# Expert product 3 in the bank of the centring, the choices' weights brought to their bank by ScalarE and VectorE, another order of loads and work, and the last quarters normalised by VectorE

## The chip, the cores and the metric

The kernel runs on one core of one Trainium2 chip. The metric is the time of one execution on the device in microseconds (us), the median over runs; lower is better.

## What is computed

Two blocks, each behind a layer norm and added to its input. The first sends every token through the two experts that its row of indices names, with weights; the second is a gated feed-forward network with integer weights.

```python
def _L0_xattn_ref(x, weights, ensembles, proj_in, proj_out):      # 8 experts, 128 -> 256 -> 128
    h = jax.nn.relu(jnp.einsum('edi,bsi->bsed', proj_in, x))
    o = jnp.einsum('eid,bsed->bsei', proj_out, h)
    onehot = jax.nn.one_hot(ensembles, E, dtype=x.dtype)
    gate = jnp.einsum('bks,bkse->bse', weights, onehot)
    return jnp.einsum('bsei,bse->bsi', o, gate)
...
    gate = jnp.einsum('bsd,hd->bsh', x, wg)                        # 128 -> 384 -> 128
    up = jnp.einsum('bsd,hd->bsh', x, wu)
    h = jax.nn.silu(gate) * up
    return jnp.einsum('bsh,dh->bsd', h, wd)
x = x + _L0_xattn_ref(_layernorm(x), ctx_512, itok, proj_in, proj_out)
x = x + _L0_ffn_ref(_layernorm(x), w_gate, w_up, w_down)
```

x has 16 x 64 = 1024 tokens of 128 features; each token has 64 weights and 64 indices of experts from 0 to 7.

## The kernel before

Features lie on the 128 partitions, tokens along the free axis: two halves of 512 tokens (`half`), in the feed-forward part four quarters of 256 (`quarter`). Every product is made of three matmuls: each operand is split into a rounded high part (`nh`, `hh`, `weh`, `fh`) and the rest (`nl`, `hl`, `wel`, `fl`), and high x high, low weight x high and high weight x low are summed in PSUM (`by_hi`, `by_lo`).

**Expert part.** `STEPS` is 16 (two halves x 8 experts), with `CH` = 2 chunks of the hidden size each, so m runs over 32 chunks. For chunk m TensorE makes `first_product(m)` into the bank `hid[m % 3]`; ScalarE takes the rectified high part to `hh` (`hi_hidden`), VectorE the rest to `hl` (`lo_hidden`, which frees the bank); `second_product(m)`, issued three chunks later (`LAG`), sums into `outp[n % 2]`. The gate of expert n is a matmul of ones with a mask: VectorE's `mask(n)` compares `ids` with n and multiplies by the choices' weights, which lie in the bank `chl_ps`; ScalarE copies the gate out (`gate_copy`), VectorE multiplies (`apply_gate`) and GpSimd adds to `acc` (`accumulate`). The weights come to `chl_ps` by one matmul with the identity per half (`show_choices`, in chunks 3 and 17): rows 0 to 63 are the high part, rows 64 to 127 the low part, made by `hi_routing` and `lo_routing`. Expert weights arrive by DMA and are split too: ScalarE writes `weh` (`hi_expert`), GpSimd `wel` (`lo_part`, `lo_expert`). The first half begins with a centred x (`centre_x`, in the banks `tr_ps` and `gate_ps`) and has its rstd multiplied in afterwards (`spread_rstd`, `rescale_sum`, `add_x`); the second is normalised from `x_tok` by `normalise` on ScalarE and turned by `turn_norm`. The second norm begins with `turn_y`.

**Feed-forward part.** For k from 0 to 11, `gate_up(k)` makes six matmuls of 256 columns, ScalarE `silu(k)`, VectorE `multiply(k)`, ScalarE `hi_prod(k)`, GpSimd or VectorE `lo_prod(k)`, and `down(k)` three matmuls. The last two quarters' norm is made meanwhile: `turn_y`, `layernorm_stats` on VectorE, `reciprocal_root` on GpSimd, the shift on VectorE, `normalise` on ScalarE, `turn_norm` on TensorE, and from there `hi_norm` and `lo_norm`.

Each engine works through its own list in program order; what stands behind a waiting instruction waits too. The lists are written out by hand in the blocks of the five engines, and semaphores join them. SyncE issues nearly all loads, in one list.

Of the kernel before, what the change touches and what calls it, by code (L numbers as in the profile page):

```python
# [5 lines left out]
def xattn_ffn_program(  # L6
# [34 lines left out]
    P = 128  # L41
# [13 lines left out]
    SPARE = (M - CH) % HB  # L55
# [14 lines left out]
    MASK_BY_POOL = E  # L70
    WARM = 6
# [4 lines left out]
    with ExitStack() as ctx:  # L76
# [19 lines left out]
        ident_r = sb("ident_r", [P, P], f32r)  # L96
# [63 lines left out]
        norm_act_ready = sem("norm_act_ready")  # L160
        nh_ready = sem("nh_ready")
# [8 lines left out]
        ident_rounded = sem("ident_rounded")  # L170
# [43 lines left out]
        def lo_count(e, i):  # L214

            return 1 + e + 2 * i if e < 2 else 2 * e + 1 + i
# [19 lines left out]
        def turned_tile(g, i):  # L236
            b = i - GROUPS[g].start
            return group_bank(g)[:, b * P:(b + 1) * P]

# [15 lines left out]
        def _(sp):  # L255
# [43 lines left out]
        def _(pool):  # L299
            def lo_part(e, i):  # L300
# [3 lines left out]
                                        ALU.subtract).then_inc(w_lo, 1)  # L304

# [104 lines left out]
            for k in BY_POOL:  # L410
                if k in (0, 1):
                    reciprocal_root(LN2 + 1 + k)
# [5 lines left out]
        def _(act):  # L418
# [48 lines left out]
            def hi_hidden(m):  # L467
# [3 lines left out]
                nc.scalar.activation(hh[:, m % HR, :], hid[m % HB][:, :], ACT.Relu).then_inc(hh_ready, 1)  # L471
# [26 lines left out]
            act.wait_ge(ident_ready, 1)  # L498
            nc.scalar.activation(ident_r[:, :], ident[:, :], ACT.Copy).then_inc(ident_rounded, 1)
            hi_second_expert(1)  # L500
            for m in range(M):
                n = m // CH

                if m == 14:
# [4 lines left out]
                if 9 <= m < 9 + TPH:  # L509
                    normalise(0, m - 9)  # L510
                if 26 <= m < 26 + TPH:
                    normalise(LN2, m - 26)
                if m % CH:
                    if E - 1 <= n < E + 2:
                        float_ffn(n + 1 - E)
                    if n == 1:
                        hi_expert(4)
# [500 lines left out]
```

## Time and profile before

| | us |
|---|---|
| median of 3 runs | 76.55 (76.36 to 76.56) |
| profiled execution, its own time | 75.83 |
| span of its trace | 74.0 |
| TensorE busy | 69.7 |
| VectorE busy | 59.6 |
| ScalarE busy | 50.6 |
| GpSimd busy | 51.6 |

The span runs from the first to the last instruction of the trace; the 1.83 us that the execution took beyond it lie around the program. The granted clock of TensorE was 1.00 of full speed in every stretch. Busy times of TensorE come from modelled ends of pipelined matmuls: the pace is read from one start to the next.

### The profile page before, as it was taken

To read this page: it belongs to the slowest core of one execution; us is meant where nothing else is said; L and a number is where in the kernel's file an instruction comes from. 1 tells how busy PE (TensorE), PEld (TensorE's weight loads), DVE (VectorE), ACT (ScalarE), POOL (GpSimd) and SP (SyncE) were. 2 spreads that over 40 slices of the span, in tenths; PEclk is the share of its full clock that TensorE was granted. 3 is DMA by queue.
4 is the path that set the end of the run, shared out by engine and by line. 5 is a ranking of instruction groups with operands and counts; after the bars stand their busy time and mean duration, and the time that the engine had idled before them with its cause. 6 is when DMAs were issued, how large, how long until landed. Compare 5 with 4: busy or idle time off the path is not lost.

```text
span 74.0 us, 1264 instructions
## 1 busy us (share of the span) xinstructions
PE 69.7 (94%) x365; PEld 58.3 (79%) x365; DVE 59.6 (81%) x136; ACT 50.6 (68%) x110; POOL 51.6 (70%) x58
## 2 busy tenths in 40 slices
PE   2999899999999999999999999999999999999960
PEld 2778478878887888888887888788889997999940
DVE  0039899999999999966669999799989797487770
ACT  1637948986997685967865374598853649899810
POOL 5337959359994758999959447949975489577800
DMA  0899999960000000000000000000000000000224
GB/s 8 266 340 257 280 371 372 414 261 17 0 0 0 0 4 13 0 0 0 0 0 0 0 0 9 0 0 4 0 0 0 0 0 0 0 9 0 71 71 142
DMA packets 3462, 5.38 MB, mean 73 GB/s; under 512 B 384, under 2 KB 1664, under 8 KB 3456
## 3 DMA queue, kind: packets, MB, share of 16 engines
q1 hardware_dynamic: 3168, 5.05, 19.9%
q10 hardware_dynamic: 288, 0.26, 1.1%
q8 instruction: 3, 0.05, 0.3%
q14 instruction: 3, 0.02, 0.1%
HBM read 4.78 MB, written 0.52 MB: 72 GB/s over the span
## 4 chain that ended last, share of the span: by engine, by line
PE 85%; DMA 5%; SPq 2%; DVE 2%; ACT 1%; issue 1%
PE hid L810 13%; PE hid L814 12%; PE hid L811 12%; PE outp L814 12%; PE outp L810 12%; PE outp L811 11%; DMA we<-w_experts 5%; PE gate_ps L806 5%; PE tr_ps L766 2%; PE chl_ps L810 1%; PE chl_ps L814 1%; SPq L274 1%; PE tr_ps L783 1%; PE chl_ps L811 1%; DVE hl L624 1%; ACT hh L471 1%
## 5 line engine op out<-in xcount | busy, mean ns | idle before, releaser
L471 ACT ACTIVATE hh<-hid 128x512 fp32r<-128x512 f32 x32 | 19.1, 599 | 8.3 <-PE hid L814 7.7
L624 DVE SCALAR_TENSOR_TENSOR hl<-hid,hh 128x512 fp32r<-128x512 f32 x32 | 21.7, 681 | 1.8 <-ACT hh L471 1.8
L356 POOL TENSOR_TENSOR acc<-acc,gated 128x512 f32<-128x512 f32 (+1 forms) x14 | 17.4, 1244 | 6.6 <-DVE gated L635 6.2
L810 PE MATMUL hid<-nh,weh 128*128 128x512 f32 x30 | 12.3, 409 | 0.4 <-DVE hl L624 0.4
L814 PE MATMUL outp<-hl,weh 128*128 128x512 f32 (+1 forms) x32 | 12.3, 384 | 0.0
L810 PE MATMUL outp<-hh,weh 128*128 128x512 f32 (+1 forms) x32 | 12.3, 383 | 0.0
L811 PE MATMUL outp<-hh,wel 128*128 128x512 f32 (+1 forms) x32 | 12.3, 383 | 0.0
L814 PE MATMUL hid<-nl,weh 128*128 128x512 f32 x30 | 11.7, 391 | 0.0
L811 PE MATMUL hid<-nh,wel 128*128 128x512 f32 x30 | 11.7, 390 | 0.0
L635 DVE TENSOR_TENSOR gated<-outp,gbc 128x512 f32<-128x512 f32 (+1 forms) x15 | 10.0, 665 | 0.8 <-PE outp L814 0.7
L465 ACT ACTIVATE gbc<-gate_ps 128x512 f32<-128x512 f32 x16 | 9.5, 595 | 1.0 <-PE gate_ps L806 1.0
L617 DVE SCALAR_TENSOR_TENSOR msk<-ids,chl_ps 128x512 fp32r<-128x512 int32 x15 | 10.2, 678 | 0.0
L308 POOL TENSOR_TENSOR wel<-we,weh 128x512 fp32r<-128x512 f32 x6 | 8.3, 1377 | 0.9 <-ACT weh L421 0.8
L341 POOL TENSOR_TENSOR rstd<-veps,neg_half 128x4 f32<-128x4 f32 (+1 forms) x5 | 4.5, 896 | 4.5 <-DVE veps L574 4.4
L810 PEld LDWEIGHTS hid<-nh,weh 128*128 128x128 f32 x30 | 5.6, 188 | 2.2 <-DVE hl L624 0.8
L364 POOL TENSOR_TENSOR fl<-prod,fh 128x256 fp32r<-128x256 f32 x8 | 5.8, 737 | 2.2 <-ACT fh L482 2.1
L811 PEld LDWEIGHTS outp<-hh,wel 128*128 128x128 f32 x32 | 6.0, 188 | 1.3
L814 PEld LDWEIGHTS outp<-hl,weh 128*128 128x128 f32 x32 | 6.0, 188 | 1.2
L810 PEld LDWEIGHTS outp<-hh,weh 128*128 128x128 f32 x32 | 6.0, 188 | 1.2
L814 PEld LDWEIGHTS hid<-nl,weh 128*128 128x128 f32 x30 | 5.6, 188 | 1.2
L811 PEld LDWEIGHTS hid<-nh,wel 128*128 128x128 f32 x30 | 5.7, 188 | 0.8
L806 PE MATMUL gate_ps<-msk,ones 128*128 128x512 f32 x16 | 6.3, 394 | 0.0
(110 smaller groups left out, 149.6 us busy)
## 6 DMA issues: line engine op xcount, KB each, us to landing
we<-w_experts SPq DMA_DIRECT2D x6, 256.0 KB, 6.8
wf<-w_ffn SPq DMA_DIRECT2D x1, 576.0 KB, 8.1
cw<-ctx_kt SPq DMA_DIRECT2D x2, 256.0 KB, 5.7
ids<-ids_kt SPq DMA_DIRECT2D x2, 256.0 KB, 6.3
xt<-x_tok SPq DMA_DIRECT2D x2, 256.0 KB, 6.6
out_feat<-res SPq DMA_DIRECT2D x4, 128.0 KB, 1.7
we<-w_experts ACTq DMA_DIRECT2D x2, 128.0 KB, 3.3
xf<-x_feat SPq DMA_DIRECT2D x2, 128.0 KB, 3.0
```

The lines of the kernel that those rows point to most:

```text
L308: nc.gpsimd.tensor_tensor(wel[:, e, :], we[:, e, :], weh[:, e, :].bitcast(f32), ALU.subtract).then_inc(w_lo, 2)
L356: nc.gpsimd.tensor_tensor(a, before, gated[:, n % 2, c], ALU.add).then_inc(acc_done, 1)
L364: nc.gpsimd.tensor_tensor(fl[:, k, :], prod[:, k % PR, :], fh[:, k, :].bitcast(f32), ALU.subtract).then_inc(fl_pool_ready, 1)
L465: nc.scalar.activation(gbc[:, n % 2, :], gate_ps[:, :], ACT.Copy).then_inc(gbc_ready, 1)
L471: nc.scalar.activation(hh[:, m % HR, :], hid[m % HB][:, :], ACT.Relu).then_inc(hh_ready, 1)
L617: nc.vector.scalar_tensor_tensor(out=msk[:, n % MR, :], in0=half(ids, h), scalar=float(n % E), in1=chl_ps[:, :], op0=ALU.is_equal, op1=ALU ...
L624: nc.vector.scalar_tensor_tensor(out=hl[:, m % HR, :], in0=hid[m % HB][:, :], scalar=0.0, in1=hh[:, m % HR, :].bitcast(f32), op0=ALU.max, ...
L635: nc.vector.tensor_tensor(dst, step_sum(n, c), gbc[:, n % 2, c], ALU.mult).then_inc(gated_ready, 1)
L806: nc.tensor.matmul(gate_ps[:, :], ones[:, :], msk[:, n % MR, :], start=True, stop=True).then_inc(gate_done, 1)
L810: nc.tensor.matmul(dst, wh, xh, start=start, stop=False)
L811: nc.tensor.matmul(dst, wl, xh, start=False, stop=False)
L814: return nc.tensor.matmul(dst, wh, xl, start=False, stop=stop)
```

## The change

- **Bank of product 3.** `first_product(3)` writes `tr_ps`, free once the centred x is read, so chunk m above 3 takes `hid[(m - 1) % 3]` (`hid_bank`), and the products 4 to 6 wait for the `hl` of four chunks earlier, the later ones of three. `SPARE` follows.
- **Weights of the choices.** The two identity matmuls and the copy `ident_r` go. ScalarE's `show_choices(h)` writes the bank `chl_ps`: for the first half the high rows 0 to 63 straight from `cw`, and VectorE's `lo_routing` writes the low rows 64 to 127 there; for the second half ScalarE copies all rows from `chl`. VectorE rounds rows 64 to 127 only.
- **Loads.** The second part of expert 1 comes ahead of the choices' weights, expert 3 ahead of the indices.
- **Order.** GpSimd splits expert 0 whole before expert 1, and expert 2 in two instructions (`lo_expert_in_two`); its first `reciprocal_root` stands behind expert 5. `HI_AT` and `MASK_AT` place ScalarE's `hi_expert` and VectorE's first masks; the gate of expert 0 comes a chunk later. Statistics and `turn_norm(0)` move by up to six chunks. In chunk 8 `second_product(5)` precedes `first_product(8)`.
- **Last quarters.** VectorE's `normalise_tiles` takes the place of the shift and of ScalarE's `normalise`. GpSimd does `lo_prod(0)` ahead of the `reciprocal_root`s, both turns and three `gate_up` stand earlier, and ScalarE's list there is rewritten.

```diff
@@ sync: loads
             load_part(0, 1)
+            load_part(1, 1)
             load_weights_of_choices(0)
-            load_part(1, 1)
             load_expert(2)
+            load_expert(3)
             load_choices(0)
-            load_expert(3)
@@ gpsimd
-            for i in range(2):
-                lo_part(0, i)
-                lo_part(1, i)
-            for e in range(2, 5):
+            lo_part(0, 0)
+            lo_part(0, 1)
+            lo_part(1, 0)
+            lo_part(1, 1)
+            lo_expert_in_two(2)
+            for e in range(3, 5):
                 lo_expert(e)
-            reciprocal_root(0)
             for n in range(1, STEPS - 1):
                 if n + 4 < E:
                     lo_expert(n + 4)
+                if n == 1:
+                    reciprocal_root(0)
...
-            for k in BY_POOL:
-                if k in (0, 1):
-                    reciprocal_root(LN2 + 1 + k)
+            lo_prod(0)
+            for k in range(2):
+                reciprocal_root(LN2 + 1 + k)
+            for k in BY_POOL[1:]:
                 lo_prod(k)
@@ scalar
+            def show_choices(h):
+                if h == 0:
+                    act.wait_ge(cw_in[0], 16)
+                    src, rows = cw, slice(0, P // 2)
+                else:
+                    act.wait_ge(chl_ready, HALVES)
+                    act.wait_ge(mask_ready, E)
+                    src, rows = chl, slice(0, P)
+                nc.scalar.activation(chl_ps[rows, :], half(src, h)[rows, :], ACT.Copy).then_inc(chl_shown, 1)
...
-            act.wait_ge(ident_ready, 1)
-            nc.scalar.activation(ident_r[:, :], ident[:, :], ACT.Copy).then_inc(ident_rounded, 1)
             hi_second_expert(1)
+            show_choices(0)
@@ vector
+            def normalise_tiles(g):
+                dve.wait_ge(rstd_ready, g + 1)
+                for i in GROUPS[g]:
+                    nc.vector.tensor_scalar(xn[:, i, :], turned_tile(g, i), mv[:, i, 0:1], rstd[:, i:i + 1],
+                                            ALU.subtract, ALU.mult).then_inc(norm_ready, 1)
...
-                nc.vector.tensor_copy(half(chl, h), half(cw, h)).then_inc(chi_ready, 1)
+                nc.vector.tensor_copy(half(chl, h)[P // 2:P, :], half(cw, h)[P // 2:P, :]).then_inc(chi_ready, 1)
...
+                dve.wait_ge(chl_shown, h + 1)
+                nc.vector.tensor_tensor(chl_ps[P // 2:P, :], half(cw, h)[P // 2:P, :],
+                                        half(chl, h)[P // 2:P, :].bitcast(f32), ALU.subtract).then_inc(chl_ready, 1)
@@ tensor
-                if m >= HB:
-                    pe.wait_ge(hl_ready, m - HB + 1)
+                if m == HB:
+                    pe.wait_ge(nl_ready, 1)
+                elif m > HB:
+                    pe.wait_ge(hl_ready, m - HB + (0 if m <= 2 * HB else 1))
...
+                if m == 4 * CH:
+                    second_product(m - LAG)
                 if m < M:
                     first_product(m)
-                if m == CH + 1:
-                    show_choices(0)
-                if m == CH * E + 1:
-                    show_choices(1)
-                if m % CH == 0 and m > LAG:
+                if m == 5:
+                    gate(0)
+                if m % CH == 0 and m > LAG + 1:
                     gate(m // CH - 2)
```

TensorE at the start of the expert part, from product 2 on. Names are `out<-moving,weights`; the number of the bank stands behind `hid`. Before:

```order
L810 MATMUL hid2<-nh,weh 128x512
L811 MATMUL hid2<-nh,wel 128x512
L814 MATMUL hid2<-nl,weh 128x512
L810 MATMUL hid0<-nh,weh 128x512
L811 MATMUL hid0<-nh,wel 128x512
L814 MATMUL hid0<-nl,weh 128x512
L792 MATMUL chl_ps<-chl,ident_r 128x512
L810 MATMUL outp0<-hh,weh 128x512
L811 MATMUL outp0<-hh,wel 128x512
L814 MATMUL outp0<-hl,weh 128x512
L810 MATMUL hid1<-nh,weh 128x512
L811 MATMUL hid1<-nh,wel 128x512
```
After:

```order
L841 MATMUL hid2<-nh,weh 128x512
L842 MATMUL hid2<-nh,wel 128x512
L845 MATMUL hid2<-nl,weh 128x512
L841 MATMUL tr_ps<-nh,weh 128x512
L842 MATMUL tr_ps<-nh,wel 128x512
L845 MATMUL tr_ps<-nl,weh 128x512
L841 MATMUL outp0<-hh,weh 128x512
L842 MATMUL outp0<-hh,wel 128x512
L845 MATMUL outp0<-hl,weh 128x512
L841 MATMUL hid0<-nh,weh 128x512
L842 MATMUL hid0<-nh,wel 128x512
L845 MATMUL hid0<-nl,weh 128x512
```
Product 3 is the second triple: from `hid0`, which chunk 0 has filled, it goes to `tr_ps`, and the identity matmul behind it is gone.

VectorE in the same chunks, from the first `hl` on (`msk` is a mask). Before:

```order
L624 SCALAR_TENSOR_TENSOR hl<-hid0,hh 128x512
L606 TENSOR_TENSOR chl<-cw,chl 64x512
L624 SCALAR_TENSOR_TENSOR hl<-hid1,hh 128x512
L617 SCALAR_TENSOR_TENSOR msk<-ids,chl_ps 128x512
L624 SCALAR_TENSOR_TENSOR hl<-hid2,hh 128x512
L617 SCALAR_TENSOR_TENSOR msk<-ids,chl_ps 128x512
L624 SCALAR_TENSOR_TENSOR hl<-hid0,hh 128x512
L617 SCALAR_TENSOR_TENSOR msk<-ids,chl_ps 128x512
L566 BN_STATS stats<-xt 128x6 x2
L569 BN_AGGR mv<-stats 128x2 x2
```
After:

```order
L658 SCALAR_TENSOR_TENSOR hl<-hid0,hh 128x512
L639 TENSOR_TENSOR chl_ps<-cw,chl 64x512
L658 SCALAR_TENSOR_TENSOR hl<-hid1,hh 128x512
L658 SCALAR_TENSOR_TENSOR hl<-hid2,hh 128x512
L651 SCALAR_TENSOR_TENSOR msk<-ids,chl_ps 128x512
L658 SCALAR_TENSOR_TENSOR hl<-tr_ps,hh 128x512
L651 SCALAR_TENSOR_TENSOR msk<-ids,chl_ps 128x512
L658 SCALAR_TENSOR_TENSOR hl<-hid0,hh 128x512
L651 SCALAR_TENSOR_TENSOR msk<-ids,chl_ps 128x512
L669 TENSOR_TENSOR acc<-outp0,gbc 128x512
L591 BN_STATS stats<-xt 128x6 x2
```
The first mask stood behind the second `hl` and stands behind the third now. The statistics stood ahead of the fifth `hl`; that `hl` and the first multiplication by a gate (`acc`) stand ahead of them now. The subtract of the choices writes the bank.

VectorE in the feed-forward part, from the second product (`prod`) on. Before:

```order
L652 TENSOR_TENSOR prod<-hid1,sg 128x256
L566 BN_STATS stats<-gate_ps 128x6 x2
L569 BN_AGGR mv<-stats 128x2 x2
L574 TENSOR_SCALAR veps<-mv 128x2
L580 SCALAR_TENSOR_TENSOR shift<-mv,rstd 128x2
L652 TENSOR_TENSOR prod<-chl_ps,sg 128x256
L580 SCALAR_TENSOR_TENSOR shift<-mv,rstd 128x2
L652 TENSOR_TENSOR prod<-hid0,sg 128x256
L596 TENSOR_TENSOR nl<-tr_ps,nh 128x256
L652 TENSOR_TENSOR prod<-hid2,sg 128x256
L596 TENSOR_TENSOR nl<-gate_ps,nh 128x256
L652 TENSOR_TENSOR prod<-hid1,sg 128x256
```
After:

```order
L686 TENSOR_TENSOR prod<-hid0,sg 128x256
L591 BN_STATS stats<-gate_ps 128x6 x2
L594 BN_AGGR mv<-stats 128x2 x2
L599 TENSOR_SCALAR veps<-mv 128x2
L612 TENSOR_SCALAR xn<-tr_ps,mv,rstd 128x128 x2
L686 TENSOR_TENSOR prod<-chl_ps,sg 128x256
L612 TENSOR_SCALAR xn<-gate_ps,mv,rstd 128x128 x2
L628 TENSOR_TENSOR nl<-tr_ps,nh 128x256
L686 TENSOR_TENSOR prod<-hid2,sg 128x256
L686 TENSOR_TENSOR prod<-hid1,sg 128x256
L686 TENSOR_TENSOR prod<-hid0,sg 128x256
L628 TENSOR_TENSOR nl<-gate_ps,nh 128x256
```
The two shifts are gone, two pairs of `xn` have come in their places, and the `nl` of the third quarter stands ahead of the fourth product.

## Rows read from the trace of the kernel before

**Rows 1.** The page's head: span, busy time of each engine.
```profile
span 74.0 us, 1264 instructions
...
PE 69.7 (94%) x365; PEld 58.3 (79%) x365; DVE 59.6 (81%) x136; ACT 50.6 (68%) x110; POOL 51.6 (70%) x58
```

**Rows 2.** The page's chain that ended last, shares by engine.
```profile
PE 85%; DMA 5%; SPq 2%; DVE 2%; ACT 1%; issue 1%
```

**Rows 3.** Timeline, TensorE, start. Start us, us, engine, line, op, out<-in, count, idle before.
```profile
7.65 0.39 PE L814 MATMUL hid<-nl,weh 128*128 128x512 f32 x1
8.40 0.50 PE L810 MATMUL hid<-nh,weh 128*128 128x512 f32 x1 [0.36 <-DVE hl L624]
...
10.28 0.50 PE L810 MATMUL hid<-nh,weh 128*128 128x512 f32 x1
...
19.98 0.39 PE L806 MATMUL gate_ps<-msk,ones 128*128 128x512 f32 x1
```

**Rows 4.** Timeline, VectorE, start.
```profile
6.28 0.94 DVE L601 CAST chl<-cw 128x512 fp32r<-128x512 f32 x1
7.65 0.69 DVE L624 SCALAR_TENSOR_TENSOR hl<-hid,hh 128x512 fp32r<-128x512 f32 x1 [0.42 <-ACT hh L471]
8.38 0.69 DVE L606 TENSOR_TENSOR chl<-cw,chl 64x512 fp32r<-64x512 f32 x1
9.10 0.69 DVE L624 SCALAR_TENSOR_TENSOR hl<-hid,hh 128x512 fp32r<-128x512 f32 x1
...
10.40 0.68 DVE L624 SCALAR_TENSOR_TENSOR hl<-hid,hh 128x512 fp32r<-128x512 f32 x1
11.01 0.68 DVE L617 SCALAR_TENSOR_TENSOR msk<-ids,chl_ps 128x512 fp32r<-128x512 int32 x1
```

**Rows 5.** Timeline, ScalarE, start.
```profile
7.02 0.60 ACT L471 ACTIVATE hh<-hid 128x512 fp32r<-128x512 f32 x1
7.52 0.62 ACT L421 ACTIVATE weh<-we 128x512 fp32r<-128x512 f32 x1
...
10.24 0.63 ACT L421 ACTIVATE weh<-we 128x512 fp32r<-128x512 f32 x1 [1.13 <-DMA we<-w_experts]
```

**Rows 6.** Timeline, GpSimd, start.
```profile
8.47 1.76 POOL L308 TENSOR_TENSOR wel<-we,weh 128x512 fp32r<-128x512 f32 x1
11.02 2.68 POOL L308 TENSOR_TENSOR wel<-we,weh 128x512 fp32r<-128x512 f32 x2 [0.79 <-ACT weh L421]
```

**Rows 7.** Timeline, TensorE, between 30 and 40 us.
```profile
30.91 0.39 PE L792 MATMUL chl_ps<-chl,ident_r 128*128 128x512 f32 x1
...
39.81 0.41 PE L783 MATMUL tr_ps<-ident,acc 128*128 128x128 f32 x2
```

**Rows 8.** Timeline, GpSimd, between 31 and 40 us.
```profile
31.06 1.02 POOL L341 TENSOR_TENSOR rstd<-veps,neg_half 128x4 f32<-128x4 f32 x1
...
38.37 1.30 POOL L360 TENSOR_TENSOR acc<-scaled,xf 128x512 f32<-128x512 f32 x1 [0.80 <-DVE scaled L641]
```

**Rows 9.** Timeline, TensorE, last part.
```profile
60.02 0.28 PE L811 MATMUL hid<-nh,wfl 128*128 128x256 f32 x1
...
61.34 0.28 PE L810 MATMUL outp<-fh,wfh 128*128 128x256 f32 x1
...
61.85 0.44 PE L766 MATMUL tr_ps<-ident,xn 128*128 128x128 f32 x2
...
62.42 0.39 PE L814 MATMUL outp<-fl,wfh 128*128 128x256 f32 x1
...
71.18 0.28 PE L814 MATMUL outp<-fl,wfh 128*128 128x256 f32 x1
```

**Rows 10.** Timeline, VectorE, ScalarE and GpSimd, last part.
```profile
58.46 0.50 DVE L566 BATCH_NORM_STATS2 stats<-tr_ps 128x6 f32<-128x128 f32 x2
...
59.45 0.71 POOL L341 TENSOR_TENSOR rstd<-veps,neg_half 128x2 f32<-128x2 f32 x1 [1.30 <-DVE veps L574]
...
60.99 0.81 ACT L443 ACTIVATE xn<-tr_ps,shift,rstd 128x128 f32<-128x128 f32 x2 [0.84 <-DVE shift L580]
```

More of the change, by code:

```diff
@@ L304, in lo_part, with lo_expert_in_two @@
                                         ALU.subtract).then_inc(w_lo, 1)
+            def lo_expert_in_two(e):
+                pool.wait_ge(w_hi, e - 1)
+                for i in range(2):
+                    c = slice(i * CH * P, (i + 1) * CH * P)
+                    nc.gpsimd.tensor_tensor(wel[:, e, c], we[:, e, c], weh[:, e, c].bitcast(f32),
+                                            ALU.subtract).then_inc(w_lo, 1)
             def lo_expert(e):
@@ L531, in _ @@
             silu(0)
+            hi_prod(0)
             silu(1)
-            hi_prod(0)
             silu(2)
+            silu(3)
             hi_prod(1)
-            normalise(LN2 + 1, 0)
-            normalise(LN2 + 1, 1)
-            silu(3)
+            silu(4)
+            hi_norm(LN2 + 1)
+            silu(5)
             hi_prod(2)
-            hi_norm(LN2 + 1)
-            normalise(LN2 + 2, 0)
-            normalise(LN2 + 2, 1)
-            silu(4)
+            hi_norm(LN2 + 2)
             hi_prod(3)
-            hi_norm(LN2 + 2)
-            silu(5)
             hi_prod(4)
-            for k in range(6, K):
+            hi_prod(5)
+            silu(6)
+            for k in range(7, K):
                 silu(k)
                 hi_prod(k - 1)
-                if k in (8, 10):
-                    scale_sum((k - 8) // 2)
+                if k in (9, 10):
+                    scale_sum(k - 9)
             hi_prod(K - 1)
@@ L690, in _ @@
                     lo_routing(0)
-                if m in (1, 2):
-                    mask(m - 1)
-                if m % CH and m > 1:
-                    if m < M - 1 and m // CH + 1 != MASK_BY_POOL:
+                if m in MASK_AT:
+                    mask(MASK_AT.index(m))
+                if m == 8:
+                    normalise(0)
+                if m == 14:
+                    lo_norm(0)
+                if m == 9:
+                    mask(5)
+                if m % CH and m > 3:
+                    if m < M - 1 and m // CH + 1 > MASK_BY_POOL:
                         mask(m // CH + 1)
@@ L763, in turn_norm @@
                     pe.wait_ge(nl_ready, 1)
-                pe.wait_ge(norm_act_ready, GROUPS[g].stop - TPH)
+                if g > LN2:
+                    pe.wait_ge(norm_ready, GROUPS[g].stop - GROUPS[LN2].stop)
+                else:
+                    pe.wait_ge(norm_act_ready, GROUPS[g].stop - TPH)
                 for i in GROUPS[g]:
@@ L784, in turn_y @@
                 last.then_inc(y_turned, 1)
-            def show_choices(h):
-                pe.wait_ge(ident_rounded, 1)
-                pe.wait_ge(chl_ready, h + 1)
-                if h > 0:
-                    pe.wait_ge(mask_ready, E)
-                nc.tensor.matmul(chl_ps[:, :], ident_r[:, :], half(chl, h),
-                                 start=True, stop=True).then_inc(chl_shown, 1)
             def gate(n):
@@ L956, in _ @@
             gate_up(5)
+            turn_norm(LN2 + 1)
             down(0)
-            turn_norm(LN2 + 1)
             down(1)
-            gate_up(6)
             turn_norm(LN2 + 2)
+            for k in range(6, 9):
+                gate_up(k)
             down(2)
-            gate_up(7)
             down(3)
-            gate_up(8)
-            down(4)
             gate_up(9)
             gate_up(10)
+            down(4)
             down(5)
```

72 lines of the change are left out of this document (35 added, 37 removed).

## The prediction

> **What bounds the kernel now.** I read the head of the page first: TensorE is busy 69.7 of 74.0 us, VectorE next with 59.6 [rows 1]. Then the chain that ended last: 85% of it is TensorE, 5% the first load [rows 2]. So only two things pay: fewer matmuls, or fewer moments in which TensorE stands still. For the second I read TensorE's timeline from start to start. A matmul of 512 columns keeps a pace: from the start at 10.28 to the one at 19.98 there are 42, of which the first took 0.11 longer after a pause, so (9.70 - 0.11) / 42 = 0.228 us each [rows 3]. One of 256 columns takes (61.34 - 60.02) / 11 = 0.120 [rows 9]. Between 10.3 and 61.3 us the starts keep this pace but for the turns, so the standing still lies at two ends: 7.9 to 10.3 us, and behind 61.3 us. The reader is to see that a VectorE that is 81% busy over the span hardly ever stops TensorE in between, and that from 8 to 30 us it is nevertheless nearly full, with 0.61 from one 512-column operation to the next [rows 4]. It is the engine that a faster start runs into.
>
> **The start: bank of product 3, and no identity matmul.** The last matmul of product 2 starts at 7.65, so TensorE is free for the next at 7.88. Product 3 waits there until 8.40 for the first `hl`, which ends at 8.34 [rows 3, 4]. Then come product 3 (3 matmuls), the identity matmul and the second product 0 (3), and product 4 starts at 10.28, whose wait is for expert 2's low weights: GpSimd's subtract ends at 8.47 + 1.76 = 10.23 [rows 3, 6]. In the changed kernel product 3 asks only for the centred x, long read, and starts at 7.88; six matmuls later, at 7.88 + 6 x 0.228 = 9.25, product 4 is due. That is 10.28 - 9.25 = 1.03 us earlier, if the low weights are there. They come in two pieces now. ScalarE's rounding of expert 2 ended at 7.52 + 0.62 = 8.14 [rows 5]; ScalarE writes the choices ahead of its first `hh` now, as soon as their load has landed, which I put 0.1 later than the first `hh` stood, so 8.24. A piece of 256 columns is half of 2.68 / 2 = 1.34 [rows 6], 0.67, or 0.75 with its fixed part: 8.27 to about 9.0. Covered by 0.2.
>
> **What stands against it there.** The same piece now meets VectorE's subtract of the choices (L606 before), due when the first `hl` is through, at about 7.75 + 0.6 = 8.35. The rows show what such a meeting costs: L606 started at 8.38, GpSimd's subtract at 8.47, and that took 1.76 where its two successors took 1.34 each; the cast of the choices on VectorE took 0.94 while GpSimd worked on its pieces [rows 4, 6]. So either one can be held up by the other, and the starts of 8.27 and 8.35 are close to a tie. If GpSimd is first (I take this one, by its 0.08 us), VectorE's subtract runs from 9.0, and the next `hl` start at 9.7 and 10.3 (0.72 behind a subtract, then 0.61 [rows 4]), the first mask, which stands behind them, at 10.9, ending at 11.6. The gate of expert 0 wants it behind product 5: 9.25 + 9 x 0.228 = 11.30. TensorE waits 0.35. If nothing were held up, the mask would end at 10.9 and the wait be nothing; if VectorE is first, the piece ends at about 9.0 + 0.75 = 9.8, and product 4 waits 0.55 and takes 0.11 more to start. The ends are 0 and 0.66, I take 0.35.
> This is a rule of the Trainium skill too (SBUF — State Buffer, "Who interferes with whom"): a VectorE operation that has two SBUF inputs and a GpSimd operation that reads SBUF share a port pair, and the first to issue keeps it for its whole length, the other blocks. The 1.76 us row bears it out. By a rule of no interference the sum would be 0.35 us better, by this one with VectorE first 0.31 worse.
>
> **The loads.** Expert 3 takes the place of the indices and they its place. In the old order expert 3 had landed at 10.24, when ScalarE, which waited for it, started [rows 5]. By position the indices now land about then, and the first mask is not due before 10.2 to 10.9: hidden, and worth 0.3 to 0.7 if they came 0.7 later. The choices' weights change places with 128 KB and were used by a cast that ended at 7.22; the cast has half the rows now and ends before the first `hl`, or is held up by GpSimd as before. Nothing.
>
> **The middle.** The identity matmul of the second half goes from 30.91: 0.23 us [rows 7]. Its work goes to ScalarE, as a copy of 0.5 to 0.6 behind chunk 15 that waits for GpSimd's low rows; queued behind it are the next `hh` and the gate copies, and VectorE reads those `hh` more than 1 us later, since the statistics stand ahead of them: nothing. The rest of the reordering frees no time of TensorE; the question is whether it still covers. With everything 1.0 us earlier on TensorE and VectorE back to back from 7.7 us, I added VectorE's list up at 0.61 a piece, 0.6 and 0.8 for a pair of statistics without and with the variance: `hl` 7 ends at 18.2, wanted by product 10 at 18.4; the third mask 0.2 before its gate; `hl` 10 at 22.6 for 22.9. These covers are 0.0 to 0.4 us, thin but there. The moved statistics feed a long chain on GpSimd: its `reciprocal_root` at 31.06, then the mask in two, two sums, `rescale_sum` and the sum with x, which ends at 38.37 + 1.30 = 39.67, where TensorE's turn starts at 39.81 [rows 7, 8]. That is 8.6 us, back to back. I have the variances at 30.0 now, so 38.6, and the turn due at 39.81 - 1.03 - 0.23 + 0.35 = 38.9. It covers by 0.3.
>
> **The last quarters.** Before, the turn of the third quarter stood behind `down(0)` and waited until 61.85; the fourth waits behind it in turn (the matmul at 62.42 took 0.39 where one takes 0.28). From 61.34 to the end of the last start, 71.18 + 0.12 = 71.30, lie 9.96 us. The work in them is 72 matmuls at 0.120 = 8.64, and two turns with their restarts at about 0.2 = 0.4. So 0.9 us are waits [rows 9]. In the changed kernel the turn is due at 61.34 itself. The statistics of the third quarter end as before; GpSimd does `lo_prod(0)` first now, so its root, which ended at 59.45 + 0.71 = 60.16, ends near 60.3. VectorE is through the fourth quarter's statistics by 60.5 and normalises two tiles: two 128-column reads of PSUM took 0.50 as statistics, two on ScalarE 0.81 [rows 10]. So `xn` stands at 61.0 to 61.3, where ScalarE gave it at 60.99 + 0.81 = 61.80. The wait is gone; the three `gate_up` behind the second turn give the fourth quarter and the products 3 to 5 two more us. I take 0.8 of the 0.9, and 0.3 to 0.9 as ends, as ScalarE now has `hi_prod` 3 to 5 in a row. The last chain (`silu(11)`, `multiply`, `hi_prod`, `lo_prod`) is the same, hangs on the last `gate_up` and moves with it.
>
> **The sum.** 1.03 + 0.23 + 0.8 - 0.35 = 1.71 us off the path. The profiled execution took 75.83 (span 74.0), so it becomes 74.1 (span 72.3). The median of the runs before was 76.55, 0.72 more than that execution; taken from it the forecast is 74.85 us.
>
> **The rivals.**
> - *Every cover holds*: the mask comes in time. 1.03 + 0.23 + 0.9 = 2.16 less, 74.4 us. For it: VectorE's statistics stand later now, so its early list is short. Against: the tie at 8.3 us.
> - *VectorE becomes the bound between 10 and 30 us.* One more hold-up of 0.6 us, as GpSimd's subtract showed with 1.76 for 1.34 and VectorE's cast with 0.94, and the thin covers are gone: `hl` 7, the mask and the turn at 38.9 all come late by about the same 0.6, which is paid once. 74.85 + 0.6 = 75.45 us. For it: six pieces of GpSimd's splitting now start early. Against: most of VectorE's operations there read PSUM and one SBUF tile, and their rows are alike.
> - *The tail's gain does not come*: ScalarE has to serve `silu` 4 and 5, two `hi_norm` and the products in one stretch. With none of the 0.8, 75.65 us.
> - *Slower than before.* The first half's list on VectorE runs at the pace that it shows around 9 us, 0.70 from one start to the next [rows 4], instead of 0.61. From 9.7 to 30 us it holds some 33 operations, so it would be 3.0 us late at the variances, less 0.3 of cover: 2.7 lost against 1.71 gained from there, 77.5 us. It decides from an average of 0.67 on. Against it: behind 10.4 the rows show 0.61 with GpSimd working beside.
> - *The change doesn't do what it says* can be left out: the order of the instructions shows both identity matmuls gone.
>
> **How the numbers follow.** The forecast with a few tenths on either side 0.5; every cover 0.15; VectorE the bound 0.2; the tail's gain missing 0.08; slower 0.03; about the same, by two of the losses at once, 0.04. The range leaves out less than 2 in 10: from 74.2 (all covers and 0.2 of the run's own scatter) to 75.9. A difference of 0.3%, 0.23 us, is about what a measurement of this kernel can tell from none. Faster by more 0.93, within 0.04, slower 0.03.
>
> **What would show each step.** Product 3 starts 0.23 after the last matmul of product 2, and product 4 at 9.2 to 9.4; a row of TensorE with an idle time put down to VectorE's mask at the gate near 11.3. One 128x256 subtract of GpSimd or the choices' subtract of VectorE longer by its partner. The turn of the second norm near 38.9 without a wait. No stop longer than 0.1 behind the first turn of the last part, the last matmul near 69.5, VectorE's `xn` at 0.25 to 0.4 each. Wrong would be the forecast if product 4 still waited for low weights, if `mask` or `hl` waits stood at several places between 12 and 30 us, or if the second quarter's turn waited for the sum with x.

## The result, and the profile after

The changed kernel takes 75.37 us in the median (75.05 to 75.8), beside 76.45 (76.24 to 76.56) for the kernel before on the same chip: a ratio of 0.9864, 95% interval 0.9821 to 0.9907, so 1.08 us less. The forecast was 74.85. The profiled execution took 75.30 us, the one before 75.83. The head of the page after, which answers to [rows 1], and its chain, which answers to [rows 2]:

```profile
span 73.5 us, 1256 instructions
PE 69.5 (95%) x363; PEld 58.5 (80%) x363; DVE 60.6 (82%) x138; ACT 49.5 (67%) x107; POOL 51.5 (70%) x59
...
PE 95%; POOL 1%; DVE 1%; issue 0%; POOLq 0%
```

Two identity matmuls fewer, and all the same a TensorE that is hardly less busy: a first sign that something else in this execution cost TensorE time. Its timeline (start, length, engine, line, operation, operands) of the start, behind it the turn of the second norm, the two turns of the last part and the last matmul:

```profile
4.02 1.06 PE L785 MATMUL tr_ps<-xf,centre 128*128 128x256 f32 x2
4.87 1.06 PE L785 MATMUL gate_ps<-xf,centre 128*128 128x256 f32 x2
...
6.16 0.44 PE L854 MATMUL hid<-nl,weh 128*128 128x256 f32 x1
6.39 0.41 PE L856 MATMUL hid<-nh,wel 128*128 128x256 f32 x1
6.61 0.31 PE L852 MATMUL hid<-nh,weh 128*128 128x256 f32 x1
6.76 0.28 PE L854 MATMUL hid<-nl,weh 128*128 128x256 f32 x1
...
7.71 0.40 PE L841 MATMUL hid<-nh,weh 128*128 128x512 f32 x1
7.94 0.40 PE L842 MATMUL hid<-nh,wel 128*128 128x512 f32 x1
8.18 0.39 PE L845 MATMUL hid<-nl,weh 128*128 128x512 f32 x1
8.40 0.40 PE L841 MATMUL tr_ps<-nh,weh 128*128 128x512 f32 x1
...
9.78 0.39 PE L841 MATMUL hid<-nh,weh 128*128 128x512 f32 x1
...
11.62 0.40 PE L845 MATMUL hid<-nl,weh 128*128 128x512 f32 x1
12.10 0.47 PE L837 MATMUL gate_ps<-msk,ones 128*128 128x512 f32 x1
12.41 0.40 PE L841 MATMUL outp<-hh,weh 128*128 128x512 f32 x1
...
39.84 0.63 PE L823 MATMUL tr_ps<-ident,acc 128*128 128x128 f32 x4
...
61.49 0.44 PE L806 MATMUL tr_ps<-ident,xn 128*128 128x128 f32 x2
...
62.56 0.38 PE L806 MATMUL gate_ps<-ident,xn 128*128 128x128 f32 x2
...
70.56 0.36 PE L845 MATMUL outp<-fl,wfh 128*128 128x256 f32 x1
```

Product 2 is at 7.71 here; before it was at 7.18, although TensorE's list up to it is the same. The kernel before, the same stretch:

```profile
4.02 0.81 PE L748 MATMUL tr_ps<-xf,centre 128*128 128x256 f32 x2
4.67 0.59 PE L748 MATMUL gate_ps<-xf,centre 128*128 128x256 f32 x2
...
5.77 0.38 PE L823 MATMUL hid<-nl,weh 128*128 128x256 f32 x1
5.99 0.28 PE L825 MATMUL hid<-nh,wel 128*128 128x256 f32 x1
6.10 0.28 PE L821 MATMUL hid<-nh,weh 128*128 128x256 f32 x1
6.22 0.28 PE L823 MATMUL hid<-nl,weh 128*128 128x256 f32 x1
...
7.18 0.40 PE L810 MATMUL hid<-nh,weh 128*128 128x512 f32 x1
```

A 256-column matmul lasts 0.22 to 0.23 from start to start at first and 0.12 later: the lower and the higher of TensorE's two levels, 1.2 and 2.4 GHz, while the granted clock stands at 1.00 in every slice of both, so the pace alone tells the level. TensorE works without a pause ahead of it in both kernels; before, the centring is already quicker (its second row starts 0.65 behind the first, after it is 0.85) and the experts' products are in the quick pace from 5.99; after, the slow pace lasts until 6.61. Over the 14 traces of this case (three of them with the old start) product 2 starts between 7.18 and 8.35, and the trace of before that I forecast from is the earliest of all. The old start has 7.18 to 7.48 and the new one 7.34 to 8.35; the ranges overlap, and the medians speak against a part of the change in it: put to its trace, the median of before stands for a product 2 at about 7.18 + 0.62 = 7.80, that of after for 7.71 + 0.07 = 7.78 (estimates, which take all the rest as fixed). So I count from the start of product 2:

| | before | after | difference |
|---|---|---|---|
| product 2 | 7.18 | 7.71 | +0.53 |
| product 2 to the turn of the second norm | 32.63 | 32.13 | -0.50 |
| from there to the last matmul | 31.37 | 30.72 | -0.65 |
| from there to the end of the span (rounded) | 2.8 | 2.9 | +0.09 |
| profiled execution | 75.83 | 75.30 | -0.53 |

Without its first line the change brought 0.50 + 0.65 - 0.09 = 1.06 us, which is the 1.08 of the medians. My sum was 1.71: 0.91 up to the turn and 0.8 behind it.

**The start.** VectorE's timeline answers to [rows 4], GpSimd's to [rows 6]:

```profile
8.18 0.69 DVE L658 SCALAR_TENSOR_TENSOR hl<-hid,hh 128x512 fp32r<-128x512 f32 x1 [0.42 <-ACT hh L499]
8.90 1.14 DVE L639 TENSOR_TENSOR chl_ps<-cw,chl 64x512 f32<-64x512 f32 x1
10.07 1.29 DVE L658 SCALAR_TENSOR_TENSOR hl<-hid,hh 128x512 fp32r<-128x512 f32 x2
11.28 0.68 DVE L651 SCALAR_TENSOR_TENSOR msk<-ids,chl_ps 128x512 fp32r<-128x512 int32 x1
...
19.84 0.68 DVE L605 SCALAR_TENSOR_TENSOR shift<-mv,rstd 128x4 f32<-128x4 f32 x1
...
30.73 0.26 DVE L599 TENSOR_SCALAR veps<-mv 128x4 f32<-128x4 f32 x1
...
60.72 0.72 DVE L612 TENSOR_SCALAR xn<-tr_ps,mv,rstd 128x128 f32<-128x128 f32 x2
```

```profile
8.74 1.89 POOL L316 TENSOR_TENSOR wel<-we,weh 128x256 fp32r<-128x256 f32 x2 [0.39 <-ACT weh L438]
...
19.21 1.30 POOL L369 TENSOR_TENSOR acc<-acc,gated 128x512 f32<-128x512 f32 x1
...
31.07 1.03 POOL L354 TENSOR_TENSOR rstd<-veps,neg_half 128x4 f32<-128x4 f32 x1
...
38.39 1.30 POOL L373 TENSOR_TENSOR acc<-scaled,xf 128x512 f32<-128x512 f32 x1 [0.81 <-DVE scaled L675]
```

Product 3 starts 0.22 behind the last matmul of product 2 and product 4 2.07 behind product 2, where it was 3.10 [rows 3]: 1.03 us. The two subtracts meet as forecast with GpSimd first, and hold each other: 1.14 for 64x512 on VectorE, 1.89 for two pieces on GpSimd. The gate of expert 0 stands at 12.10, 0.48 behind the matmul ahead of it, and the next start is 0.31 on: 0.33 more than two paces, where I had 0.35. **The middle** is where it fails: the sum with x ends at 38.39 + 1.30 = 39.69 and the turn starts 0.15 behind, at 39.84. Before, these were 39.67 and 39.81 [rows 7, 8]; I had forecast 0.3 of cover between them, and there is none. But most of what is missing was lost ahead of the turn: counted from product 2, product 19 starts at 26.00 where it was at 26.58, 0.58 earlier and not the 0.91 of my sum, and the turn adds a loss of 0.08 to those 0.33. **The tail:** `xn` on VectorE takes 0.72 for two tiles, from 60.72, and the turn follows 0.13 behind its due time.

### The profile page after: what moved, and what is told of

It reads as the page before. It is cut to its first block, busy times and chain, and to the rows that moved or that the text cites. A ratio compares the mean times of both kernels' runs of the same rounds, so it can differ in the third digit from the quotient of the medians.

```text
span 73.5 us, 1256 instructions
## 1 busy us (share of the span) xinstructions
PE 69.5 (95%) x363; PEld 58.5 (80%) x363; DVE 60.6 (82%) x138; ACT 49.5 (67%) x107; POOL 51.5 (70%) x59
## 4 chain that ended last, share of the span: by engine, by line
PE 95%; POOL 1%; DVE 1%; issue 0%; POOLq 0%
PE hid L841 13%; PE hid L845 12%; PE hid L842 12%; PE outp L845 12%; PE outp L841 12%; PE outp L842 12%; PE gate_ps L837 5%; PE outp L776 4%; PE tr_ps L806 2%; PE gate_ps L785 1%; PE tr_ps L785 1%; PE tr_ps L823 1%; PE chl_ps L842 1%; PE chl_ps L841 1%; PE chl_ps L845 1%; PE hid L854 1%
## 5 line engine op out<-in xcount | busy, mean ns | idle before, releaser
L499 ACT ACTIVATE hh<-hid 128x512 fp32r<-128x512 f32 x31 | 18.4, 601 | 8.7 <-PE hid L845 8.3
L658 DVE SCALAR_TENSOR_TENSOR hl<-hid,hh 128x512 fp32r<-128x512 f32 x31 | 20.8, 678 | 0.6 <-ACT hh L499 0.6
L321 POOL TENSOR_TENSOR wel<-we,weh 128x512 fp32r<-128x512 f32 x5 | 6.5, 1300 | 2.1 <-ACT weh L438 2.0
```

Source lines behind the costliest of these rows:

```text
L321: nc.gpsimd.tensor_tensor(wel[:, e, :], we[:, e, :], weh[:, e, :].bitcast(f32), ALU.subtract).then_inc(w_lo, 2)
L499: nc.scalar.activation(hh[:, m % HR, :], hid_bank(m)[:, :], ACT.Relu).then_inc(hh_ready, 1)
L658: nc.vector.scalar_tensor_tensor(out=hl[:, m % HR, :], in0=hid_bank(m)[:, :], scalar=0.0, in1=hh[:, m % HR, :].bitcast(f32), op0=ALU.max, ...
```

## The experiments

Positions in a trace are counted from product 2's start ("from product 2"); medians are given with the ratio to the kernel before beside them. Edits are against the changed kernel unless something else is said. Against the changed kernel (0.9821 to 0.9907) the intervals of two variants stand apart, those of the start alone and of the useless operation, both slower; between the others the medians do not decide, and the traces, one of each, carry the argument.

**The two ends apart.** The tail alone, on the kernel before:

```diff
-            for k in BY_POOL:
-                if k in (0, 1):
-                    reciprocal_root(LN2 + 1 + k)
+            lo_prod(0)
+            for k in range(2):
+                reciprocal_root(LN2 + 1 + k)
+            for k in BY_POOL[1:]:
...
-            normalise(LN2 + 1)
+            normalise_tiles(LN2 + 1)
```

> The kernel before with the last part alone as in the changed one (order of the feed-forward part on all engines, two tiles of each late quarter normalised by VectorE). Theory: the parts add up, and this one is worth what TensorE's timeline of the changed kernel shows behind 58.2 us, 0.6 us: 75.85 of 76.45, ratio 0.992. Rival: the wait for xn only went because the start was earlier; then nothing, ratio 1.000. Second reading, on the clock: if TensorE's clock rises by chance early (4.4 us) or late (6.7 us), product 2 starts at 7.2 or 7.7 whatever the kernel, and the profiled execution's time moves by 0.5 with it.

Measured: turn to last matmul 30.75 (31.37 before), product 2 to the turn 32.81, 75.52 us (0.9898, 0.9854 to 0.9943). The tail is worth 0.62 in the trace. The start and middle alone, on the changed kernel with the old last part:

```diff
-            gate_up(5)
-            turn_norm(LN2 + 1)
-            down(0)
+            gate_up(5)
+            down(0)
+            turn_norm(LN2 + 1)
...
-            normalise_tiles(LN2 + 1)
+            normalise(LN2 + 1)
```

> The changed kernel with its last part as before (ScalarE's normalise, old order behind 56 us). Theory: from product 2 to the turn of the second norm TensorE took 39.81 - 7.18 = 32.63 us before and 39.84 - 7.71 = 32.13 after, since the turn waits for GpSimd's sum with x, which VectorE's list feeds; so this part is worth 0.5 us: 75.95, ratio 0.9935. Rival (the sum of the prediction, the missing part being the clock's late rise alone): 1.03 + 0.23 - 0.35 = 0.91 us, 75.55, ratio 0.988.

Measured: product 2 to the turn 32.14, turn to last matmul 31.35, 75.81 us (0.9947, 0.9915 to 0.9979). The two parts are independent of one another: 0.49 up to the turn here and 0.62 behind it there, beside 0.50 and 0.65 in the whole. The start alone shows one thing more: its product 4 waited for expert 2's low weights and started 2.72 from product 2, 0.65 later than the 2.07 of the changed kernel's trace, and the turn came no later for it (32.14 and 32.13). So TensorE's early start was not what set the turn.

**What holds the turn: GpSimd's chain or VectorE's list.** First the mask in two goes from GpSimd to VectorE, which shortens the chain ahead of the turn and lengthens VectorE's list behind the variances:

```diff
                     reciprocal_root(1)
-                    mask_in_two(MASK_BY_POOL)
...
                     apply_gate((m - LAG) // CH)
+                if m == 16:
+                    mask(E)
```

> The changed kernel with the mask of expert step 8 made by VectorE in chunk 16, one instruction, instead of by GpSimd in two, 2.8 us on the chain from the first half's root to the sum with x. Theory (that chain sets the turn): the sum with x ends 2 us earlier, the turn of the second norm stands no longer for it and comes 0.1 to 0.3 us sooner after product 2 than 32.13; 0.1 to 0.3 us less than the changed kernel's 75.37. Rival (VectorE's own list sets it, by the hl of chunks 10 and 15 and the nl): the chain gets its slack, but the time stays within 0.1 us or rises, as VectorE has 0.6 us more to do there.

Measured: product 2 to the turn 31.91, 75.19 us (0.9856, 0.9806 to 0.9906). The sum with x and the turn:

```profile
37.77 1.29 POOL L373 TENSOR_TENSOR acc<-scaled,xf 128x512 f32<-128x512 f32 x1 [0.81 <-DVE scaled L674]
```

```profile
39.48 0.60 PE L824 MATMUL tr_ps<-ident,acc 128*128 128x128 f32 x4
```

The sum ends at 39.06 and the turn starts 0.42 later: GpSimd's chain no longer sets it, and still the turn has come only 0.22 nearer to product 2. What sets it now this trace does not tell by itself, as its product 4 waited for low weights too and started 2.59 from product 2, so that TensorE's own work was late. Next the same with the gate of expert 0 behind the second product 2, so that the late mask stops nobody at 11.6:

```diff
-                if m == 5:
-                    gate(0)
...
                     second_product(m - LAG)
+                if m == 5:
+                    gate(0)
```

> e3 and the gate of expert 0 issued behind second product 2 instead of ahead of it. The 0.33 us wait of TensorE for the first mask at 12.1 us goes. Theory (chain and VectorE share the bound): of the 0.33 us the turn gets 0.1 or less, since the hl of chunks 10 and 15 were late as it is: within 0.1 us of e3. Rival (the prediction's sum): 0.33 us less than e3.

Measured: product 2 to the turn 32.04, 75.40 us (0.9892, 0.9847 to 0.9937), no better than without the move. TensorE no longer waits at 11.6 and waits 0.27 in all between 13.56 and 14.29 instead, and this wait is not VectorE's: the second gate needs the bank `gate_ps`, and ScalarE copies the first gate out of it until 13.90, since that gate came later.

```profile
13.30 0.60 ACT L492 ACTIVATE gbc<-gate_ps 128x512 f32<-128x512 f32 x1 [0.32 <-PE gate_ps L835]
```

```profile
13.95 0.19 PEld L835 LDWEIGHTS gate_ps<-msk,ones 128*128 128x128 f32 x1 [0.43 <-ACT gbc L492]
```

So the move exchanged one wait for another. But product 4 is on time here (2.08), GpSimd's sum ends 0.42 ahead of the turn again, and weight loads still waited 0.21 to 0.31 for VectorE's `hl` and `nl` at 23.92, 29.30 and 31.99: with the chain out of the way, the turn is 0.09 nearer than in the changed kernel (32.13), and VectorE's list holds the rest. Then the count the other way: one useless 512-column operation (0.6 us) in VectorE's list behind product 9, whose result nobody reads:

```diff
                     mask(5)
+                    nc.vector.scalar_tensor_tensor(out=scaled[:, :], in0=half(ids, 0), scalar=5.0,
+                                                   in1=chl_ps[:, :], op0=ALU.is_equal, op1=ALU.mult)
```

> The changed kernel with one useless 512-column operation more on VectorE, in chunk 9 (a mask written to a tile that is free then): 0.6 us. Theory (VectorE works from the first hl to the sum with x without a gap, and that chain sets the turn): the turn comes 0.6 later, 32.27 after the first hl, and the time is 75.9 to 76.0. Rival (TensorE is the bound there and VectorE has a few tenths of slack): 0.1 to 0.3 later.

Measured: from the second `hl` to the turn 30.35, where it is 29.77, 29.77, 29.77, 29.76 and 29.76 in five traces that keep the changed kernel's masks (the changed kernel twice, the start alone, and the edits "indices first" and "one SBUF operand" below), and 29.89 in the sixth (the later copy); 75.79 us (0.9948, 0.9916 to 0.9981). So 0.58 of 0.6 us reach the turn. From the first `hl`, by which I had put the expectation, it is 32.03 and not 32.27 (31.66 in the changed kernel's trace), since the second `hl` starts 1.68 behind the first here and 1.89 there, where the choices' subtract between the two took 1.14 and not 0.70. VectorE has no slack left between product 9 and the turn, and its timeline shows no idle time from the second `hl` to the variances in ten of the eleven traces with the new start: that is the rival I had given 0.2, in a milder form.

**The load of the choices and of expert 2.** The indices back ahead of expert 3:

```diff
             load_expert(2)
-            load_expert(3)
             load_choices(0)
+            load_expert(3)
             load_tokens(1)
```

> The changed kernel with the indices loaded ahead of expert 3 again. Seen so far: expert 2, whose load ended before 7.52 us in the kernel before and in the tail alone, let ScalarE begin its rounding only at 8.04, 8.57 and 8.67 in three of four traces that have the new order of loads, and in two of them TensorE waited 0.65 and 0.46 us at product 4 for its low weights. Theory (expert 3 right behind it slows expert 2's load): ScalarE rounds expert 2 at its place behind the first hh, product 4 follows without a wait, and the time is 0.1 to 0.3 us under the changed kernel's 75.37; the first mask comes no later. Rival (the landing scatters by itself): ScalarE waits for expert 2 here too, same time.

Measured: 75.36 us (0.9899, 0.9854 to 0.9943), no change; product 2 to the turn 32.52. Together with the mask by VectorE (both diffs as above):

> e3 (the mask of step 8 by VectorE) with the old place of the indices' load. If both theories hold (chain of the sum with x, load of expert 2), it is the fastest so far: 0.1 to 0.3 us under e3's 75.19. If the landing scatters by itself, it equals e3.

Measured: 75.08 us (0.9835, 0.9786 to 0.9884); no difference from the mask alone that the intervals tell. Its trace has 32.54 from product 2 to the turn (31.91 with the mask alone): expert 3, loaded later now, kept ScalarE waiting 1.14, and with it VectorE 0.85 ahead of `hl` 3. So the old place of the indices can have a cost of its own. Both kernels were run once more as they are:

> The changed kernel once more, for its clock and its loads. Theory: the clock's rise falls where it likes (5 to 7.5 us) and product 2 starts between 7.3 and 8.1 with it; from product 2 to the turn of the second norm 32.1 us again, and from there to the last matmul 30.7. Rival: the first trace's late rise at 6.7 us was the change's own; then it is at 6.6 to 6.8 again.

> The kernel before once more. Theory: from product 2 to the turn 32.6, from there to the last matmul 31.4 us as in the first trace, whatever the clock does; a rise later than the 4.4 us of the first trace is likely, since most of its executions take 76.45 us and that one took 75.83. Rival: its clock rises before 4.5 us again and the change moved it.

Measured: before, 76.04 us in the one execution, product 2 at 7.40, 32.62 from there to the turn and 31.38 behind it, the same as in the first trace to 0.01. After: 75.52 us (0.9891, 0.9825 to 0.9957), product 2 at 7.58, 30.74 behind the turn, but 32.76 ahead of it instead of 32.13. ScalarE's timeline in that trace, with the idle time ahead of its copy of the choices:

```profile
6.25 0.71 ACT L483 ACTIVATE weh<-we 128x256 fp32r<-128x256 f32 x2
7.52 0.60 ACT L463 ACTIVATE chl_ps<-cw 64x512 f32<-64x512 f32 x1 [0.55 <-DMA cw<-ctx_kt]
8.06 0.58 ACT L499 ACTIVATE hh<-hid 128x512 fp32r<-128x512 f32 x1
```

The copy waits for its load, and the first `hh` behind it on ScalarE starts 0.51 later than in the first trace (7.55). The first `hl` starts 1.09 behind product 2 (0.47 in the first trace), the second at 10.57. With the indices first the copy waited too (0.31, at 7.28). So the copy goes behind the first `hh`:

```diff
             hi_second_expert(1)
-            show_choices(0)
             for m in range(M):
...
                 hi_hidden(m)
+                if m == 0:
+                    show_choices(0)
```

> The changed kernel with ScalarE's copy of the choices' weights behind its first hh instead of ahead of it. Seen: in three traces the first hl starts 0.47 after product 2 (as before the change), in two (e5, e7), where the choices' load landed at 7.3 and 7.5, it starts 0.85 and 1.09 after it, and in all four traces with GpSimd's mask the turn of the second norm comes 31.67 after the first hl. Theory: here the first hl stands 0.47 after product 2 whenever that load lands, the turn 31.7 after it unless the subtract behind it must wait, and the median falls by 0.1 to 0.2 us to 75.2. Rival: the first hh's place in ScalarE's list does not matter; expert 2's rounding comes 0.5 later instead, product 4 waits for its low weights by 0.3 or more, and the time stays or rises.

Measured: the first `hl` 0.48 behind product 2, 31.89 from there to the turn, 75.24 us (0.9877, 0.9821 to 0.9933). The load had landed in time in this trace (6.43), so it does not show the protection that was meant, and product 4 waited 0.25 for expert 2's low weights. That the turn came 0.24 nearer goes with the second `hl`, which starts 1.52 behind the first and not 1.89: the choices' subtract between them took 0.70 here.

**The meeting of the two subtracts.** ScalarE writes all 128 rows of the choices into PSUM and VectorE's subtract reads them there, so that it has one SBUF operand instead of two:

```diff
-                    src, rows = cw, slice(0, P // 2)
+                    src, rows = cw, slice(0, P)
...
-                nc.vector.tensor_tensor(chl_ps[P // 2:P, :], half(cw, h)[P // 2:P, :],
+                nc.vector.tensor_tensor(chl_ps[P // 2:P, :], chl_ps[P // 2:P, :],
```

> The changed kernel in which ScalarE copies all 128 rows of the choices' weights to the bank and VectorE's subtract reads them there, so that it has one operand in SBUF instead of two. Theory (two SBUF operands make it and GpSimd's subtract exclude each other): VectorE's subtract takes 0.7 also beside GpSimd, where it took 1.14 in four traces; the wait of TensorE ahead of the gate of expert 0 goes (0.25 to 0.33 us); and as VectorE's list sets the turn, the turn comes 31.2 after the first hl instead of 31.67: 0.4 us off, 75.0. Rival (the subtract is long for another reason, such as the write to PSUM beside ScalarE's): 1.14 again.

Measured: 75.10 us (0.9842, 0.9778 to 0.9906), but the two subtracts did not overlap in its trace, so it says nothing on the lock. Product 2 to the turn is 32.36. It shows expert 2's load instead, on ScalarE and then on TensorE, at product 4:

```profile
8.89 0.63 ACT L438 ACTIVATE weh<-we 128x512 fp32r<-128x512 f32 x1 [1.01 <-DMA we<-w_experts]
```

```profile
10.38 0.50 PE L841 MATMUL hid<-nh,weh 128*128 128x512 f32 x1 [0.66 <-POOL wel L316]
```

All three edits in one (mask by VectorE, copy later, one SBUF operand):

> e9, e10 and e3 together on the changed kernel: ScalarE's copy behind the first hh, the subtract with one SBUF operand, the mask of step 8 by VectorE. By the theories the turn comes 31.0 to 31.2 after the first hl and that 0.47 after product 2: 31.6 after product 2 against 32.13, and the time 74.7 to 74.9. If TensorE's waits move to the low weights of expert 2, 75.1.

Measured: 31.66 from product 2 to the turn, 74.97 us (74.46 to 75.4; 0.9836, 0.9781 to 0.9891), the lowest median of all. Its interval overlaps that of the changed kernel, so it is not shown to be the faster one. VectorE and GpSimd in it:

```profile
9.55 0.71 DVE L639 TENSOR_TENSOR chl_ps<-chl_ps,chl 64x512 f32<-64x512 f32 x1
```

```profile
9.91 1.44 POOL L316 TENSOR_TENSOR wel<-we,weh 128x256 fp32r<-128x256 f32 x2 [1.33 <-ACT weh L437]
```

They overlap, VectorE first, and neither is longer than alone. With two SBUF operands and VectorE first as well, in the trace of the later copy, GpSimd pays:

```profile
8.69 0.70 DVE L640 TENSOR_TENSOR chl_ps<-cw,chl 64x512 f32<-64x512 f32 x1
```

```profile
9.04 1.63 POOL L316 TENSOR_TENSOR wel<-we,weh 128x256 fp32r<-128x256 f32 x2 [0.77 <-ACT weh L438]
```

One SBUF operand with GpSimd first, the order of the changed kernel's trace, was not met in any.

**TensorE behind product 9.** From there to the turn TensorE has the same matmuls in all kernels but for the identity matmul. The kernel before takes 32.63 - 10.76 = 21.87, so 21.64 are due without that matmul. VectorE's column runs from its first `hl` to the start of the second half's `veps`, with which the variances end:

| trace | product 9, from product 2 | VectorE to `veps` | product 9 to the turn | beyond 21.64 |
|---|---|---|---|---|
| changed kernel | 9.93 | 22.55 | 22.20 | 0.56 |
| start alone | 10.33 | 22.57 | 21.81 | 0.17 |
| mask by VectorE | 10.25 | 22.44 | 21.66 | 0.02 |
| mask by VectorE, gate later | 9.92 | 22.57 | 22.12 | 0.48 |
| useless operation | 10.14 | 22.94 | 22.36 | 0.72 |
| all three edits | 9.97 | 22.18 | 21.69 | 0.05 |

Without GpSimd's mask the loss of a TensorE that is on time falls from 0.56 to 0.48: that is the chain's share. With VectorE 0.39 shorter on top (and the gate of expert 0 in its old place) it falls to 0.05, and with VectorE longer it rises: that is VectorE's. A TensorE that comes to product 9 later by 0.3 to 0.4 loses little, since it had that time to lose.

## Why the prediction was right in sign and half a microsecond too low

Faster was right, and 75.37 lies in the range, 0.52 above the forecast and 0.08 below the rival that made VectorE the bound. The sum of 1.71 was 1.06, point by point:

- **Start, 1.03:** measured 1.03, in the trace that showed no wait for loads. In the ten other traces with the new start product 4 came 0.16 to 1.02 earlier than before, and the turn did not follow it (the start alone, above): this term was right at product 4 and not worth its size at the turn.
- **Gate of expert 0, -0.35:** measured -0.33, by the mechanism named. The Trainium skill (SBUF — State Buffer, "Who interferes with whom") has the first of the two to issue keep the shared ports; the rows agree in each order (1.14 on VectorE when GpSimd is first; 1.63 for 1.44 on GpSimd when VectorE is first), and with one SBUF operand less, VectorE first, both lengths are those of no meeting, in one trace.
- **Identity matmul, 0.23, with "These covers are 0.0 to 0.4 us, thin but there" and "It covers by 0.3": these covers are the step that failed.** I had the variances at 30.0; by the same trace's product 2 that is 30.53 here, and they stood at 30.73 + 0.26 = 30.99. From there GpSimd's chain is 8.7 us as forecast (8.6) and ends at 39.69. TensorE was due at the turn 0.91 earlier by my sum and came 0.50 earlier: 0.41 lost, 0.33 of it by product 19 and 0.08 at the turn. The stops on the way are those of weight loads (PEld) that waited for VectorE:

```profile
23.57 0.19 PEld L841 LDWEIGHTS hid<-nh,weh 128*128 128x128 f32 x1 [0.23 <-DVE hl L658]
...
28.95 0.19 PEld L845 LDWEIGHTS hid<-nl,weh 128*128 128x128 f32 x1 [0.26 <-DVE nl L628]
...
31.63 0.19 PEld L841 LDWEIGHTS hid<-nh,weh 128*128 128x128 f32 x1 [0.30 <-DVE hl L658]
```

What my list of VectorE had left out is one row. Before, and after at 19.84 (above, with GpSimd's 19.21):

```profile
17.78 0.15 DVE L580 SCALAR_TENSOR_TENSOR shift<-mv,rstd 128x4 f32<-128x4 f32 x1
17.85 0.68 DVE L624 SCALAR_TENSOR_TENSOR hl<-hid,hh 128x512 fp32r<-128x512 f32 x1
```

`shift` has 4 columns and two SBUF operands. Before, it stood ahead of GpSimd's accumulation (17.95) and cost 0.07 from start to start; after, it was issued within one that runs from 19.21 for 1.30, ended with it, and cost 20.45 - 19.84 = 0.61. All three traces with the old start and middle have 0.15 for it, all eleven with the new one 0.68 or 0.69. The trace I forecast from had shown this price itself: a `shift` of 2 columns took 0.15 at 60.81, and 0.68 at 61.70, just behind a subtract of GpSimd:

```profile
61.70 0.68 DVE L580 SCALAR_TENSOR_TENSOR shift<-mv,rstd 128x2 f32<-128x2 f32 x1 [0.41 <-POOL rstd L341]
```

```profile
61.64 1.55 POOL L364 TENSOR_TENSOR fl<-prod,fh 128x256 fp32r<-128x256 f32 x2
```

The 0.61 in place of 0.07 accounts for 0.54 of VectorE's list, and the 0.46 by which the variances were late fits it; no run moved `shift` alone, so this link is argued from rows. That VectorE's list reaches the turn is shown (0.58 of an added 0.6 from the second `hl` on; 0.43 less lost with 0.39 taken off), and so is that GpSimd's chain is the smaller part (taken away, it gave back 0.08 or 0.09). By my own signs the middle was wrong too: waits for `mask`, `hl` and `nl` stand at several places between 12 and 32 us, and the turn waits for the sum with x.
- **"I take 0.8 of the 0.9" of the tail:** right in mechanism, too large in size. It measured 0.65, and 0.62 alone. `xn` came at 0.36 a tile as forecast, but its first turn still waited 0.13. And 0.65 counts to the start of the last matmul, which lasted 0.36 where it had lasted 0.28: at the end of the span 0.56 are left.
- **The loads, "Nothing":** true of the first trace up to the first `hl`, not of the kernel. Putting the choices' copy ahead of the first `hh` made that `hh` hang on a load: one execution of the changed kernel lost 0.63 us up to the turn (32.76 for 32.13). In eight of the eleven traces with the new start TensorE sat idle at product 4 for expert 2's low weights (0.12 to 0.66); their load landed at 7.4 to 7.5 in the three traces of the old order and at 7.1 to 8.9 in these. I had costed the move by where it stands in the list and not by what it now makes wait. The exchange of indices and expert 3 is not the cause, since undoing it changed nothing; whether it is the exchange of expert 1's second part with the choices, or scatter of the loads, was not tried and stays open.
- **The base:** I subtracted from the median of before, 76.55, and so did not inherit the early clock of its trace. From the 76.45 measured beside the changed kernel the same sum gives 74.74, 0.63 below the 75.37; the higher base hid 0.10 of what the sum was wrong by.

The rival "VectorE the bound", 75.45, has the right mechanism, one more hold-up of 0.6 us by GpSimd. Its time is nearly right in part by luck: the hold-up cost 0.41 at the turn, and 0.15 in the tail, which it does not speak of, fill it up.

## What to carry over

When one engine is sped up by about a microsecond, add up the next engine's list with the lengths that its rows will have in their new places: here a 4-column operation with two SBUF operands cost 0.61 instead of 0.07, because GpSimd was busy when it was issued. A gain at the front counts only as far as the engine behind it can follow: with VectorE full, 0.65 of the start's 1.03 could be missing and the turn came at the same time. Before an operation is put ahead of the first link of a chain, ask what it waits for itself, above all a load that had slack where it was. And compare two traces from a common instruction behind the clock's rise, not from their beginning, or half a microsecond of chance goes into the verdict.

## What the runs showed of the hardware

- The quick pace of TensorE sets in at different moments of the same list: product 2 started at 7.18 and 7.40 in two traces of the kernel before, at 7.71 and 7.58 in two of the changed one, with 8.35 as the latest in all. From there the kernel before repeats to 0.01 us (32.63 and 32.62 to the turn, 31.37 and 31.38 behind it).
- A 128x4 operation of VectorE lasted 0.68 instead of 0.15 beside an accumulation of GpSimd (from 19.84 to 20.52, where that one ends at 20.51): the rest of its partner counts, not its own size.
- With VectorE's 64x512 subtract first and two SBUF operands, GpSimd's two pieces took 1.63 (0.70 on VectorE); with one operand in PSUM they took 1.44 (0.71 on VectorE). With GpSimd first and two SBUF operands VectorE's took 1.14.
